# A four-layer decoder on one core: more constant products on TensorE, one product of L1Attn moved from GpSimd to VectorE, and a new order

## The chip, the core and the metric

One core of a Trainium2 chip runs the whole program. Its engines are TensorE (PE, with its weight loads shown as PEld), VectorE (DVE), ScalarE (ACT), GpSimd (POOL) and SyncE (SP), which only issues DMAs. The metric is the device time of one execution in microseconds (us).

## The reference

The input is x of 64 sequences x 64 tokens x 128 features in float32, with a context of the same shape and two masks. Twelve sublayers follow, each `x = x + f(layernorm(x), ...)`, three for each of four layers:

- layer 0: a gated linear scan (L0Attn), cross attention with 16 heads of 64 over the context (L0Xattn), a mixture of 8 experts with a capacity (L0Ffn)
- layer 1: a linear attention with decay (L1Attn), an mLSTM cell (L1Xattn), a ternary product (L1Ffn)
- layer 2: latent attention with 8 heads (L2Attn), masked attention with 16 heads (L2Xattn), a mixture of 8 experts, two for each token (L2Ffn)
- layer 3: attention with 16 heads and rotary positions (L3Attn), masked attention with one head (L3Xattn), a mixture of 8 experts (L3Ffn)

The change touches the inner recurrence of L1Attn. With state S (4 heads x 16 keys x 32 values), query r, key k, value v and decay w of a step:

```python
def step(S, xs):
    r_t, k_t, v_t, w_t = xs
    o_t = jnp.einsum('bhk,bhkv->bhv', r_t, S) + jnp.sum(r_t * bonus * k_t, -1, keepdims=True) * v_t
    S = S * w_t[..., None] + k_t[..., None] * v_t[..., None, :]
    return (S, o_t)
```

## The kernel before

Activations lie transposed: 128 features on the partitions, tokens along the free dimension, all in float32. The tokens are cut into 8 groups of 512 (8 sequences of 64). Two streams, 0 and 1, take one group each in each of four turns, and a group goes through all twelve sublayers before the next begins. A stream has buffers of its own (`tmp0` or `tmp1`, seen as slots t0 to t15 of 512 columns, and four PSUM banks).

Each sublayer is a class with one generator for each engine (`pe_program`, `act_program`, `dve_program`, `pool_program`, `sp_program`). A generator yields between steps; a step is one or a few instructions with their waits on semaphores. `alternate` writes an engine's instructions by taking steps from the two streams in turn: the strings in `RUNS` say how many steps of one stream, then of the other, and so on, one digit for each run (base 36). An engine executes what it was given in that order, so a waiting instruction holds up everything behind it on its engine, of either stream. The strings are constants laid out ahead of time.

On TensorE a second table, `WARM`, adds constant products between steps (`keep_warm`): three digits are the steps passed since the last place, the number of products, and the PSUM half and width. One such product multiplies a constant 128x128 matrix with 128 columns of constants into a bank that `SPARE` names as unused there. It waits for nothing and nobody reads what it writes. There are 854 products in 251 places. In the trace one product is two matmuls and two weight loads, since every float32 product here is recorded as two.

L1Attn expands the state over its 16x32 entries for each head: 16 steps of 512 columns, handled two at a time as p = 0 to 7 in four work areas (`WORK`). For each p: TensorE spreads the values (L2196, step `vb`), VectorE multiplies them with the keys (L2378, `kv`), VectorE scans along time (L2384, `scan`), GpSimd multiplies the scanned state with the queries (L2412, `rt`), and after every second p TensorE sums over the keys (L2204, `os`). For p of 4 and more, `kv` waits for the sums that free its work area. The scan's decay is copied once on GpSimd (L2407, `decay`), so that it covers two steps. Each of the products and scans is 128 partitions x 1024 (or 1008) elements, and there are 64 of each in the program (8 for each stream and turn).

## Time and profile before

| | |
|---|---|
| median of three runs | 2732.94 us (2731.76 to 2741.89) |
| the profiled execution, its own time | 2746.95 us |
| its span from first to last instruction | 2745.2 us |
| TensorE busy, share of the span | 2461.8 us, 90% |
| VectorE busy | 1551.3 us, 57% |
| ScalarE busy | 1221.2 us, 44% |
| GpSimd busy | 447.7 us, 16% |
| granted clock of TensorE, mean | 0.943 of full |
| constant products (L3239) | 269.1 us of TensorE's busy time, in 1708 matmuls |

TensorE's busy time holds the constant products too, so 90% is not the share of needed work. The granted clock is a mean over the span of two levels, full (2.4 GHz) and half (1.2 GHz). A window view gives busy time of each engine, then the granted clock (PEclk) of that stretch. Where two instructions of different engines contend, the wait of the one lies inside its recorded duration and counts as busy.

### The profile page before, as it was taken

To read this page: it belongs to the slowest core of one execution; us is meant where nothing else is said; L and a number is where in the kernel's file an instruction comes from. 1 tells how busy PE (TensorE), PEld (TensorE's weight loads), DVE (VectorE), ACT (ScalarE), POOL (GpSimd) and SP (SyncE) were. 2 spreads that over 40 slices of the span, in tenths; PEclk is the share of its full clock that TensorE was granted. 3 is DMA by queue.
4 is the path that set the end of the run, shared out by engine and by line. 5 is a ranking of instruction groups with operands and counts; after the bars stand their busy time and mean duration, and the time that the engine had idled before them with its cause. 6 is when DMAs were issued, how large, how long until landed. Compare 5 with 4: busy or idle time off the path is not lost.

```text
span 2745.2 us, 56028 instructions
## 1 busy us (share of the span) xinstructions
PE 2461.8 (90%) x23694; PEld 1622.1 (59%) x23694; DVE 1551.3 (57%) x3302; ACT 1221.2 (44%) x2086; POOL 447.7 (16%) x319
## 2 busy tenths in 40 slices
PE   4999799988999989988999997988899998898888
PEld 2575355876557345577655734567655674556855
DVE  2435956446543676644654387563565439665366
ACT  2345155454344515455343543445544352454642
POOL 0001511121000251122000044012100006201220
PEclk9999999799999999899899999999999999998989
DMA  6000000462000000064200000016400000001700
GB/s 243 1 2 1 1 9 8 141 203 83 14 5 1 1 1 10 8 195 156 79 15 1 1 1 5 6 50 209 164 23 7 2 1 0 1 3 65 264 21 9
DMA packets 62010, 137.79 MB, mean 50 GB/s; under 512 B 16192, under 2 KB 32704, under 8 KB 60864
## 3 DMA queue, kind: packets, MB, share of 16 engines
q1 hardware_dynamic: 57232, 121.56, 13.4%
q0 software_dynamic: 4384, 10.36, 1.1%
q8 instruction: 188, 3.08, 0.5%
q10 hardware_dynamic: 144, 2.29, 0.2%
q14 instruction: 62, 0.51, 0.1%
HBM read 118.05 MB, written 16.12 MB: 49 GB/s over the span
## 4 chain that ended last, share of the span: by engine, by line
PE 57%; DVE 19%; issue 6%; DMA 5%; ACT 5%; POOL 4%; SPq 2%; DVEq 0%; ACTq 0%
PE psum L232 3%; DMA moe_weights<-expert_d 3%; PE psum L2512 3%; PE psum L238 3%; DVE tmp L2384 3%; PE psum L556 2%; PE psum L3239 2%; PE psum L534 2%; PE psum L517 2%; PE psum L496 2%; PE psum L904 2%; PE psum L567 2%; PE psum L915 2%; PE psum L1494 2%; DVE tmp L2378 2%
## 5 line engine op out<-in xcount | busy, mean ns | idle before, releaser
L3239 PEld LDWEIGHTS psum<-consts 128*128 128x128 f32 x1708 | 233.9, 206 | 96.3 <-issue 94.0
L3239 PE MATMUL psum<-consts 128*128 128x128 f32 x1708 | 269.1, 301 | 0.0
L2512 PE MATMUL psum<-tmp,moe_weights 128*128 128x128 f32 x1440 | 192.6, 286 | 39.3 <-DMA moe_weights<-expert_d 35.4
L2512 PEld LDWEIGHTS psum<-tmp,moe_weights 128*128 128x128 f32 x1440 | 179.2, 200 | 49.7 <-issue 43.8
L2412 POOL TENSOR_TENSOR tmp<-tmp 128x1024 f32<-128x1024 f32 x64 | 170.3, 2665 | 151.4 <-DVE tmp L2384 151.4
L2384 DVE TENSOR_TENSOR_SCAN tmp<-tmp 128x1024 f32<-128x1024 f32 x64 | 176.5, 2762 | 0.9
L261 ACT ACTIVATE tmp<-psum 128x512 f32<-128x512 f32 x104 | 62.0, 596 | 206.8 <-PE psum L232 206.8
L203 ACT ACT_TABLE_LOAD x105 | 134.7, 1283 | 20.4 <-PEq L3292 18.6
L1555 ACT COPY tmp<-psum 128x512 f32<-128x512 f32 x128 | 74.6, 584 | 132.2 <-PE psum L1481 132.0
L238 PE MATMUL psum<-tmp,consts 128*128 128x512 f32 x208 | 116.0, 645 | 10.9 <-ACT tmp L261 10.7
L1536 ACT ACTIVATE tmp<-tmp 128x512 f32<-128x512 f32 x128 | 80.6, 630 | 97.4 <-DVE tmp L1612 96.3
L1494 PEld LDWEIGHTS psum<-vbd,tmp 128*64 128x64 f32 x2048 | 79.1, 153 | 59.7 <-ACT tmp L1555 40.5
L232 PE MATMUL psum<-x,consts 128*128 128x512 f32 x176 | 102.2, 665 | 11.3 <-DVE x L2400 3.9
L2407 POOL COPY tmp<-tmp 128x512 f32<-128x512 f32 x8 | 9.9, 1241 | 626.2 <-ACT tmp L2310 626.2
L1494 PE MATMUL psum<-vbd,tmp 128*64 128x18 f32 x2048 | 92.2, 225 | 17.2 <-ACT tmp L1555 16.9
L2773 POOL DMA_INDIRECT sorted<-tmp,at_row x64 | 62.7, 980 | 262.4 <-DVE tmp L2691 110.0
L2543 PE MATMUL psum<-moe_weights,tmp 128*128 128x128 f32 x720 | 98.3, 289 | 5.0 <-DMA moe_weights<-expert_d 3.1
L1481 PE MATMUL psum<-consts,tmp 128*128 128x128 f32 x512 | 92.0, 309 | 11.9 <-ACT vbd L1546 7.1
L534 PEld LDWEIGHTS psum<-tmp 64*64 64x64 f32 x2048 | 70.1, 134 | 54.6 <-issue 44.2
L1449 PE MATMUL psum<-tmp 32*64 32x256 f32 x1024 | 93.0, 436 | 9.9 <-DVE tmp L1612 5.4
L1650 POOL TENSOR_TENSOR tmp<-tmp,consts 128x512 f32<-128x512 f32 x64 | 67.3, 1082 | 200.4 <-DVE tmp L1785 152.6
L2543 PEld LDWEIGHTS psum<-moe_weights,tmp 128*128 128x128 f32 x720 | 92.1, 203 | 11.2 <-issue 7.6
(410 smaller groups left out, 5206.8 us busy)
## 6 DMA issues: line engine op xcount, KB each, us to landing
moe_weights<-expert_d SPq DMA_DIRECT2D x120, 384.0 KB, 4.2
moe_weights<-expert_d SPq DMA_DIRECT2D x120, 192.0 KB, 3.3
moe_weights<-moe_d SPq DMA_DIRECT2D x4, 4120.0 KB, 12.3
results<-tmp SPq DMA_DIRECT2D x24, 256.0 KB, 3.1
tmp<-sorted SPq DMA_DIRECT2D x8, 512.0 KB, 3.7
tmp<-sorted SPq DMA_DIRECT2D x8, 448.0 KB, 4.5
weights<-weights_d SPq DMA_DIRECT2D x1, 2243.0 KB, 25.3
weights<-weights_d ACTq DMA_DIRECT2D x1, 2232.0 KB, 15.6
```

The source lines that it names most:

```text
L203: eng.preload_act_table_set("natural_log_exp_and_others")
L232: eng.matmul(self.centred(s), k.const("centre"), k.b(self.src, s), start=True, stop=True)\
L238: eng.matmul(k.psum[s][self.banks[1]][:], k.const("mean"), k.b(self.rstd, s), start=True, stop=True)\
L534: mm = eng.matmul(k.psum[s][0][b * T:(b + 1) * T, h * T:(h + 1) * T], k.b(f"t{9 + h // 2}", s, half)[:, at:at + T], k.b(f"t{5 + h // 2}", ...
L1449: mm = eng.matmul(k.psum[s][odd][b * T:(b + 1) * T, 0:256], k.b("t5", s, rows)[:, at:at + T], k.wide(s, 7, 4, rows)[:, (2 * t + b) * 256:( ...
L1481: mm = eng.transpose(k.psum[s][2][:, p * 128:(p + 1) * 128], self.exps(s, j)[:, p * 128:(p + 1) * 128], k.const("ident"))
L1494: mm = eng.matmul(k.psum[s][3][b * T:(b + 1) * T, half * 72 + p * 18:half * 72 + (p + 1) * 18], k.b("t12", s)[:, p * 128 + b * T:p * 128 + ...
L2384: eng.tensor_tensor_scan(w, k.wide(s, 12, 2), w, 0.0, ALU.mult, ALU.add)\
L2412: eng.tensor_tensor(w, w, k.b("t3", s).unsqueeze(1).broadcast_to([128, 2, G]), ALU.mult)\
L2512: mm = eng.matmul(k.banks[s][:, at:at + 128], self.up(name, q, j, c), self.turned(self.EACH * q + j), start=True, stop=True)
L2543: mm = eng.matmul(k.psum[s][3][:, 256 + j * 128:384 + j * 128], self.hidden(q)[:, at:at + 128], self.part("w2", q, j)[:, c * 128:(c + 1) * ...
L3239: eng.matmul(bank[:, 0:columns], k.const("centre"), k.c[:, 0:columns], start=True, stop=True)
```

## The change

Three things are changed.

1. `rt`, the product of the scanned state with the queries, is on VectorE (`dve_queries`). `rt` of p-1 stands between `kv` and `scan` of p. L1Attn has no GpSimd program any more; `decay` is a copy on ScalarE, right behind `wd`. TensorE's key sums wait for VectorE's semaphore.
2. `WARM` holds 1654 constant products in 388 places. Counted by the sublayer at whose step they stand: L1Attn 331 before and 577 now, L1Xattn 29 and 84, L1Ffn 79 and 111, L2Attn 69 and 136, L2Xattn 106 and 211, L2Ffn 100 and 200, L3Attn 82 and 167; L0Attn 15 and 26, L0Xattn 7 and 36, L0Ffn 26 and 42, L3Xattn 6 and 21, L3Ffn 4 and 43.
3. The strings of `RUNS` are new for all five engines. Of the diff one line or two of each table are shown.

```diff
--- before.py
+++ after.py
@@ -2169,11 +2169,11 @@
                                         "g", "bonus"]
                              + [a for p in n for a in [f"vb{p}"] + ([f"os{(p - 3) // 2}"] if p in (3, 5, 7) else [])] + ["os3"]
                              + [*GroupNorm.PE, "y"])
-        self.act = self.steps("l1a_act", [*Norm.ACT, "w1", "x1", "x1e", "r", "ww1", "ks", "ew", "wd", "vs", "silu", *GroupNorm.ACT])
+        self.act = self.steps("l1a_act", [*Norm.ACT, "w1", "x1", "x1e", "r", "ww1", "ks", "ew", "wd", "decay", "vs", "silu", *GroupNorm.ACT])
         self.dve = self.steps("l1a_dve", [*Norm.DVE, "delta", "delta0", "lerp"] + [f"{a}{j}" for j in range(5) for a in ("m", "in")]
-                              + ["zeros", "rbk", "clear", "bv"] + [f"{a}{p}" for p in n for a in ("kv", "scan")]
+                              + ["zeros", "rbk", "clear", "bv"]
+                              + [a for p in n for a in [f"kv{p}"] + ([f"rt{p - 1}"] if p else []) + [f"scan{p}"]] + ["rt7"]
                               + ["o", "gn", "gnw", "gated", "x"])
-        self.gps = self.steps("l1a_gps", ["decay"] + [f"rt{p}" for p in n])
         self.norm = Norm(core, self)
         self.gn = GroupNorm(core, self, "t6", lambda eng: eng.wait_ge(self.dve.sem, self.dve.at("o")), "centre_v", "mean_v")
 
@@ -2262,10 +2262,10 @@
             self.pe_spread(eng, p)
             yield
             if p in (3, 5, 7):
-                eng.wait_ge(u.gps.sem, u.gps.at(f"rt{p - 2}"))
+                eng.wait_ge(u.dve.sem, u.dve.at(f"rt{p - 2}"))
                 self.pe_key_sums(eng, (p - 3) // 2)
                 yield
-        eng.wait_ge(u.gps.sem, u.gps.at("rt7"))
+        eng.wait_ge(u.dve.sem, u.dve.at("rt7"))
         self.pe_key_sums(eng, 3)
         yield
         yield from self.gn.pe(eng)
@@ -2309,6 +2309,9 @@
         eng.wait_ge(u.dve.sem, u.dve.at("zeros"))
         eng.activation(late, early, ACT.Exp, scale=-1.0).then_inc(u.act.sem, u.act.one("wd"))
         yield
+        eng.wait_ge(u.act.sem, u.act.at("wd"))
+        eng.copy(k.b("t13", s), k.b("t12", s)).then_inc(u.act.sem, u.act.one("decay"))
+        yield
         eng.wait_ge(u.pe.sem, u.pe.at("v"))
         eng.wait_ge(u.act.sem, u.act.at("wd"))
         eng.copy(k.b("t8", s), k.psum[s][2][:]).then_inc(u.act.sem, u.act.one("vs"))
@@ -2369,21 +2372,21 @@
         eng.wait_ge(u.act.sem, u.act.at("vs"))
         eng.tensor_tensor(k.b("t2", s), k.b("t8", s), k.psum[s][0][:], ALU.mult).then_inc(u.dve.sem, u.dve.one("bv"))
         yield
-        step = lambda ap: ap.rearrange("p (o b t) -> p o b t", o=2, t=T)
         for p in range(self.STEPS // 2):
-            w = k.wide(s, self.WORK[p % 4], 2)
-            eng.wait_ge(u.pe.sem, u.pe.at(f"vb{p}"))
-            if p >= 4:
-                eng.wait_ge(u.pe.sem, u.pe.at(f"os{p // 2 - 2}"))
-            eng.tensor_tensor(step(w)[:, :, :, 1:T], early("t9").unsqueeze(1).broadcast_to([128, 2, NB, T - 1]),
-                              step(k.banks[s][:, 0:2 * G])[:, :, :, 0:T - 1], ALU.mult).then_inc(u.dve.sem, u.dve.one(f"kv{p}"))
-            yield
+            self.dve_keys(eng, p)
+            yield
+            if p:
+                self.dve_queries(eng, p - 1)
+                yield
             eng.wait_ge(u.dve.sem, u.dve.at(f"kv{p}"))
             if p == 0:
-                eng.wait_ge(u.gps.sem, u.gps.at("decay"))
+                eng.wait_ge(u.act.sem, u.act.at("decay"))
+            w = k.wide(s, self.WORK[p % 4], 2)
             eng.tensor_tensor_scan(w, k.wide(s, 12, 2), w, 0.0, ALU.mult, ALU.add)\
                .then_inc(u.dve.sem, u.dve.one(f"scan{p}"))
             yield
+        self.dve_queries(eng, 7)
+        yield
         eng.wait_ge(u.pe.sem, u.pe.at("os3"))
         eng.tensor_tensor(k.b("t6", s), k.b("t2", s), k.psum[s][2][:], ALU.add).then_inc(u.dve.sem, u.dve.one("o"))
         yield
@@ -2400,18 +2403,22 @@
         eng.tensor_tensor(k.b("x", s), k.b("x", s), k.psum[s][0][:], ALU.add).then_inc(u.dve.sem, u.dve.one("x"))
         yield
 
-    def pool_program(self, eng):
-        k, u, s = self.k, self, self.s
-        eng.wait_ge(u.act.sem, u.act.at("wd"))
-        eng.wait_ge(u.dve.sem, u.dve.at("zeros"))
-        eng.tensor_copy(k.b("t13", s), k.b("t12", s)).then_inc(u.gps.sem, u.gps.one("decay"))
-        yield
-        for p in range(self.STEPS // 2):
-            w = k.wide(s, self.WORK[p % 4], 2).rearrange("p (o n) -> p o n", o=2)
-            eng.wait_ge(u.dve.sem, u.dve.at(f"scan{p}"))
-            eng.tensor_tensor(w, w, k.b("t3", s).unsqueeze(1).broadcast_to([128, 2, G]), ALU.mult)\
-               .then_inc(u.gps.sem, u.gps.one(f"rt{p}"))
-            yield
+    def dve_keys(self, eng, p):
+        k, u, s = self.k, self, self.s
+        step = lambda ap: ap.rearrange("p (o b t) -> p o b t", o=2, t=T)
+        early = per_batch(k.b("t9", s))[:, :, 0:T - 1].unsqueeze(1).broadcast_to([128, 2, NB, T - 1])
+        eng.wait_ge(u.pe.sem, u.pe.at(f"vb{p}"))
+        if p >= 4:
+            eng.wait_ge(u.pe.sem, u.pe.at(f"os{p // 2 - 2}"))
+        eng.tensor_tensor(step(k.wide(s, self.WORK[p % 4], 2))[:, :, :, 1:T], early,
+                          step(k.banks[s][:, 0:2 * G])[:, :, :, 0:T - 1], ALU.mult).then_inc(u.dve.sem, u.dve.one(f"kv{p}"))
+
+    def dve_queries(self, eng, p):
+        k, u, s = self.k, self, self.s
+        w = k.wide(s, self.WORK[p % 4], 2).rearrange("p (o n) -> p o n", o=2)
+        eng.wait_ge(u.dve.sem, u.dve.at(f"scan{p}"))
+        eng.tensor_tensor(w, w, k.b("t3", s).unsqueeze(1).broadcast_to([128, 2, G]), ALU.mult)\
+           .then_inc(u.dve.sem, u.dve.one(f"rt{p}"))
 
 
 def add_expert(k, u, gate, eng, e, product, bank):
@@ -3169,47 +3176,51 @@
...
 RUNS = dict(
-    sp="1141c111211h331141c1321h331151c2211h2112114171424818111111",
...
-    pool="1161383322112211612117332211221151483322112211512111163322111111")
...
+    sp="1171a2211h331141c1321h331141c111211h211211113211611222114515111111",
...
+    pool="014322112211332211221133221122113322111111")
...
```

On VectorE, in L1Attn of the first turn (tmp0 and psum0 are of stream 0, tmp1 of stream 1; 128x16x63 is the product with the keys, `SCALAR_TENSOR_TENSOR ... 128x1024` the scan), there stood before:

```order
L2378 TENSOR_TENSOR tmp1<-tmp1,psum1 128x16x63
L2384 SCALAR_TENSOR_TENSOR tmp1<-tmp1 128x1024
L2378 TENSOR_TENSOR tmp1<-tmp1,psum1 128x16x63
L2388 TENSOR_TENSOR tmp0<-tmp0,psum0 128x512
L2384 SCALAR_TENSOR_TENSOR tmp1<-tmp1 128x1024
L2378 TENSOR_TENSOR tmp1<-tmp1,psum1 128x16x63
L2384 SCALAR_TENSOR_TENSOR tmp1<-tmp1 128x1024
L1082 TENSOR_TENSOR tmp0<-psum0,tmp0 128x512
L2378 TENSOR_TENSOR tmp1<-tmp1,psum1 128x16x63
```

and in the changed kernel there stands, where L2413 is the product with the keys, L2420 the product with the queries and L2385 the scan:

```order
L2385 SCALAR_TENSOR_TENSOR tmp0<-tmp0 128x1024
L2385 SCALAR_TENSOR_TENSOR tmp1<-tmp1 128x1024
L2413 TENSOR_TENSOR tmp0<-tmp0,psum0 128x16x63
L2413 TENSOR_TENSOR tmp1<-tmp1,psum1 128x16x63
L2420 TENSOR_TENSOR tmp0<-tmp0 128x1024
L2420 TENSOR_TENSOR tmp1<-tmp1 128x1024
L2385 SCALAR_TENSOR_TENSOR tmp0<-tmp0 128x1024
L2385 SCALAR_TENSOR_TENSOR tmp1<-tmp1 128x1024
L2420 TENSOR_TENSOR tmp0<-tmp0 128x1024
L2413 TENSOR_TENSOR tmp1<-tmp1,psum1 128x16x63
L2420 TENSOR_TENSOR tmp1<-tmp1 128x1024
```

Each stream's scan has now a product with the queries between itself and the product with the keys, and the two streams' scans alternate where before one stream's went alone.

On TensorE, in L2Xattn of stream 1 in the second turn (L1481 turns a head's exponentials, L1494 multiplies them with the values, L1449 makes the next scores, L3239 is the constant product), there stood before:

```order
L1481 MATMUL psum1<-consts,tmp1 128x128 x4
L3239 MATMUL psum0<-consts 128x128
L1494 MATMUL psum1<-vbd1,tmp1 64x18 x8
L1467 MATMUL psum1<-weights,tmp1 64x64 x4
L1449 MATMUL psum1<-tmp1 64x256 x4
L3239 MATMUL psum0<-consts 128x128
L1481 MATMUL psum1<-consts,tmp1 128x128 x4
L3239 MATMUL psum0<-consts 128x128 x2
L1494 MATMUL psum1<-vbd1,tmp1 64x18 x8
```

and now (L3250 is the constant product):

```order
L1481 MATMUL psum1<-consts,tmp1 128x128 x4
L3250 MATMUL psum0<-consts 128x128 x4
L1494 MATMUL psum1<-vbd1,tmp1 64x18 x8
L1467 MATMUL psum1<-weights,tmp1 64x64 x4
L1449 MATMUL psum1<-tmp1 64x256 x4
L3250 MATMUL psum0<-consts 128x128
L1481 MATMUL psum1<-consts,tmp1 128x128 x4
L3250 MATMUL psum0<-consts 128x128 x4
L1494 MATMUL psum1<-vbd1,tmp1 64x18 x8
```

The matmuls are the same and in the same order; ahead of L1494 one or two constant products have become four.

## Rows read from the trace of the kernel before

**Rows 1.** The page, parts 1 and 2: busy time of each engine, and TensorE's granted clock.

```profile
PE 2461.8 (90%) x23694; PEld 1622.1 (59%) x23694; DVE 1551.3 (57%) x3302; ACT 1221.2 (44%) x2086; POOL 447.7 (16%) x319
...
PEclk9999999799999999899899999999999999998989
```

**Rows 2.** The page, part 4: the chain that ended last, shares by engine.

```profile
PE 57%; DVE 19%; issue 6%; DMA 5%; ACT 5%; POOL 4%; SPq 2%; DVEq 0%; ACTq 0%
```

**Rows 3.** Busy time in L1Attn's four stretches; columns in the first line.

```profile
core 0: us, PE busy (x) PEld busy (x) DVE busy (x) ACT busy (x) POOL busy (x), PEclk, DMA share, GB/s
252.60:349.30 96.70, 79.63 (x532) 33.61 (x532) 90.26 (x77) 26.06 (x35) 48.17 (x21) 0.93 0.00 1
924.60:1019.90 95.30, 80.56 (x487) 39.28 (x488) 87.95 (x76) 25.55 (x32) 51.49 (x21) 0.96 0.00 1
1594.30:1693.10 98.80, 81.67 (x578) 39.24 (x577) 88.95 (x77) 26.61 (x35) 52.21 (x21) 0.91 0.00 1
2262.80:2360.30 97.50, 86.22 (x510) 43.66 (x512) 86.71 (x76) 25.81 (x33) 56.29 (x21) 0.91 0.00 1
sum 388.30, PE 328.09 PEld 155.79 DVE 353.87 ACT 104.03 POOL 208.16; mean PE 82.02 PEld 38.95 DVE 88.47 ACT 26.01 POOL 52.04
```

**Rows 4.** Busy time in two stretches of the same instructions, columns as in rows 3.

```profile
473.10:517.00 43.90, 41.92 (x320) 31.72 (x320) 24.20 (x88) 14.29 (x28) 7.86 (x8) 0.61 0.30 96
1152.10:1185.50 33.40, 29.41 (x320) 21.07 (x320) 23.40 (x88) 14.31 (x28) 7.87 (x8) 0.95 0.30 94
```

**Rows 5.** Timeline, second and first turn: constant products at either clock.

```profile
962.47 3.20 PEld L3239 LDWEIGHTS psum<-consts 128*128 128x128 f32 x28 [0.76 <-issue]
...
484.83 1.91 PE L3239 MATMUL psum<-consts 128*128 128x128 f32 x8
```

**Rows 6.** Timeline of L2Xattn's heads, second turn: products, and the matmul behind them.

```profile
1299.22 0.75 PEld L3239 LDWEIGHTS psum<-consts 128*128 128x128 f32 x6
...
1300.17 0.55 PEld L1494 LDWEIGHTS psum<-vbd,tmp 128*64 128x64 f32 x16 [0.20 <-ACT tmp L1555]
...
1301.72 0.53 PEld L3239 LDWEIGHTS psum<-consts 128*128 128x128 f32 x4
...
1302.67 0.43 PEld L1494 LDWEIGHTS psum<-vbd,tmp 128*64 128x64 f32 x12 [0.42 <-ACT tmp L1555]
```

**Rows 7.** Busy time in a stretch of L0Xattn, third turn, columns as in rows 3.

```profile
1460.00:1496.00 36.00, 35.57 (x576) 23.98 (x576) 15.65 (x44) 14.34 (x26) 0.00 (x0) 1.00 0.01 2
```

**Rows 8.** Groups of instructions by line and shape: busy, mean ns, idle before.

```profile
L2384 DVE TENSOR_TENSOR_SCAN tmp<-tmp 128x1024 f32<-128x1024 f32 x64 | 176.5, 2762 | 0.9
L2412 POOL TENSOR_TENSOR tmp<-tmp 128x1024 f32<-128x1024 f32 x64 | 170.3, 2665 | 151.4 <-DVE tmp L2384 151.4
...
L2378 DVE TENSOR_TENSOR tmp<-tmp,psum 128x1008 f32<-128x1008 f32 x64 | 75.6, 1186 | 8.8 <-PE psum L2196 8.7
...
L1612 DVE TENSOR_TENSOR tmp<-tmp,small 128x512 f32<-128x512 f32 x64 | 44.7, 698 | 1.3
```

**Rows 9.** Timeline of VectorE, third turn: start, us, what.

```profile
1644.07 3.69 DVE L2384 TENSOR_TENSOR_SCAN tmp<-tmp 128x1024 f32<-128x1024 f32 x1
...
1655.46 2.28 DVE L2384 TENSOR_TENSOR_SCAN tmp<-tmp 128x1024 f32<-128x1024 f32 x1
...
1658.24 1.19 DVE L2378 TENSOR_TENSOR tmp<-tmp,psum 128x1008 f32<-128x1008 f32 x1
1659.47 2.86 DVE L2384 TENSOR_TENSOR_SCAN tmp<-tmp 128x1024 f32<-128x1024 f32 x1
1662.25 1.17 DVE L2378 TENSOR_TENSOR tmp<-tmp,psum 128x1008 f32<-128x1008 f32 x1
...
1667.41 1.19 DVE L2378 TENSOR_TENSOR tmp<-tmp,psum 128x1008 f32<-128x1008 f32 x1
```

**Rows 10.** Timeline of all engines in the same place: GpSimd's product.

```profile
1647.84 2.36 POOL L2412 TENSOR_TENSOR tmp<-tmp 128x1024 f32<-128x1024 f32 x1 [2.23 <-DVE tmp L2384]
...
1649.38 2.97 DVE L2384 TENSOR_TENSOR_SCAN tmp<-tmp 128x1024 f32<-128x1024 f32 x1
```

More of the change, by code:

```diff
@@ new lines @@
+    pe="021231122221214142415111411112314121114341141223141314321112111212242311212151111151321215111114131121512122"
+        "321223151111121112111123117113111411133141611133212112416223144223213111314121113112311221111232281h71312111"
+        "222271cf1414145213221121i12111111211111112121213244631212212212212113161413122445312122122122131231214143415"
+        "151111231413121111121112112426112121711122511212131114131131411111211112212113121314111212333121311212131213"
+        "1131316111332212234562311133242131113132113241311111111121242a1e728281de1214254314223111h1211111121111111212"
+        "121324463121221221221211316141415152233243314241121141511316141415251514131424151512211121123241121214111312"
+        "316123112113322215111621221142311222121111231112212161211111122111122611236111221124213111313211324131111111"
+        "1121242a1e728281de1214254314223111h1111224112213141311131311132111111121311121211211124441424121111121123121"
+        "314131424115143415151111231413141415361121218112324112121411131231211111113121233222151116111122124131121313"
+        "12131131316111331113331111111481111211241214213211211111311152133113131113131113112416f324231111111111312111"
+        "111121121d8112211431321211111323113112321111111212111111122111312111124438",
@@ new lines @@
+    dve="021344433143a12263113324142112331331911111b1132315181511443114a233116112121212111111112112111111111113151111"
+        "121331314211112511143111326131532123a524153232825111924111311132311332119111121211116411711121211121111f2211"
+        "21231519141b1515552214326131211131k1115153211322111111451b31a1111211511112111312155343314511531g111312211135"
+        "271421162512241132133151115181122143141815252221235152112132111161121212121211112112111112141111111432131141"
+        "331113111531123261315324233113211112233232348251114271112172112213341111511111111111113111113411711121211121"
+        "1119532c15142e14652115316132214111k1114153211322111111451b31a1111211511112111312155343314511711218111b214211"
+        "3124121111471532334111a111111116161311231414111d213113417352421111611212121212122111141111121331111111111111"
+        "121111111211113116344171113114212325231112233232348251114272317211221334111151111111111111311111341171112121"
+        "11211119532c15142e14652115316132214111k11141592112221411211211161911531111511193221113111233412331111i113121"
+        "1131242222331123211625123415329111516113531414111d2131135153724211115112121212121221141411111214322111111111"
+        "1123111311153112326131542324452111133111123412221111637341111161131211112112151111151834a112a1iz077112121111"
+        "31111111178131113112212522114111241115411441145322351111133211521631a1b31b1914",
```

57 lines of the change are left out of this document (19 added, 38 removed).

## The prediction

> **What bounds the kernel now.** I read four views, from the whole to the place. The page first [rows 1]: TensorE is busy for 2461.8 of 2745.2 us, and its clock row shows slices at 7 to 9 tenths all along. The chain that ended last [rows 2] puts 57% on TensorE and 19% on VectorE, so TensorE sets the end in most stages and VectorE in some. The windows say where these are. In L1Attn [rows 3], from the first product with the keys in stream 0 to the residual sum of stream 1, four stretches of 388.3 us in sum, VectorE is busy for 353.87 us (91%) and TensorE for 328.09 us with its constant products among them: there VectorE is the bound. Outside L1Attn, over 2745.2 - 388.3 = 2357 us, TensorE is busy for 2461.8 - 328.1 = 2134 us and idle for 223 us.
>
> The granted clock is 0.943 on the mean. With two levels, full and half, that is 2745.2 x 0.057 x 2 = 313 us at 1.2 GHz. The program holds a good experiment on what such time costs. Two stretches run the same instructions in the same order, from L2Xattn's end in stream 0 to its end in stream 1, in the first turn and in the second [rows 4]: 320 matmuls and 88 instructions of VectorE in both. The first took 43.90 us at a clock of 0.61, the second 33.40 us at 0.95. At half clock stood 43.9 x 0.39 x 2 = 34.2 us of the one and 33.4 x 0.05 x 2 = 3.3 us of the other. So 30.9 us more at half clock cost 10.5 us, 0.34 us for each. It is under a half, which pure TensorE work would lose, because at full clock TensorE waits for others in that time.
>
> **Term 1, the clock.** 1654 constant products in place of 854 keep TensorE at work where it waited. I take it that 3/4 of the 313 us go and about 75 us stay: the places go from 251 to 388, and the heads' steps of L2Xattn, in which the slow stretch of rows 4 lies, have four products where one or two stood (the second pair of order pieces). The rest stays where TensorE waits for nothing but its own small matmuls. 238 x 0.34 = -81 us. The ends: nothing, if the half-clock stretches stay, and 313 x 0.5 = -156 us if all go and TensorE is the bound in each.
>
> **Term 2, what the products cost.** One product takes 3.20 / 14 = 0.229 us at full clock (28 weight loads are 14 products) and 1.91 / 4 = 0.48 us at half [rows 5]. There are 800 more. Of these 246 stand in L1Attn, where TensorE idles for VectorE: nothing. Of the other 554, the 444 in L1Xattn, L1Ffn, L2Attn, L2Xattn, L2Ffn and L3Attn are 102 us, against 223 us of idle time. In the heads' steps the product group ended, and the matmul behind it then waited for ScalarE: three products left 0.20 us, two left 0.42 us [rows 6]. A group of four, 0.92 us, so overruns the wait by 0.03 us, which is nothing. I cost the 444 at nothing, hidden by these waits; should a wait be shorter in the new order, each costs its 0.23 us. The 110 in L0Attn, L0Xattn, L0Ffn, L3Xattn and L3Ffn have no such cover, since there TensorE is busy for 35.57 of 36 us [rows 7]: 110 x 0.229 = +25 us. The ends are 0 and 554 x 0.229 = +127 us.
>
> **Term 3, the products with the queries on VectorE.** The trace has no product of two operands in SBUF over 1024 columns on VectorE. From below stands the product with the keys, 1186 ns for 1008 columns [rows 8], so 1.205 us for 1024; from above twice the product of 512 columns, 2 x 0.698 = 1.40 us. The first has the same width and one fixed cost, and I take 1.21: 64 x 1.21 = +77 us of VectorE. The formula of the Trainium skill (VectorE: DVE Perf Modes, The TRN2 errata) gives 1.224 us for it, and the sum would be 1 us more by it; no row here has the operation.
>
> Against that, GpSimd leaves VectorE alone. A scan takes 2.28 us where no GpSimd instruction runs beside it, and 2.86 to 3.69 where one does [rows 9]; GpSimd began at 1647.84 for 2.36 us, the scan of 1649.38 lasted 2.97 us and ended 2.15 us after GpSimd had [rows 10]. The mean is 2762 ns [rows 8], so 64 x 0.48 = -31 us. Other two-operand instructions of VectorE in the four stretches are slowed by it too: I put them at a fifth of the scans' relief, -6 us, an estimate. Net on VectorE +40 us, 10 us in each turn. In these stretches VectorE is the bound, so it stands in the path in full: nothing hides it but the 34 us in which VectorE idles in them, and those are waits inside each stream's own chain, which stays. The order moves some work of the neighbours into L1Attn (streams that alternate, first pair of order pieces), but it brings its own time of VectorE. I take +40 us. The ends: 0, and +77 if nothing is relieved.
>
> GpSimd's copy of the decay (8 times) goes to ScalarE, which is busy for 26 of 97 us there [rows 3]: nothing. Key sums, x end and DMA queues keep their places relative to their sublayers: nothing. That the order is new as a whole I cost at 0, with 15 us to both sides: it is the part that rows can't price.
>
> **The sum.** -81 + 25 + 40 = -16 us. Against the profiled execution, 2746.95, that is 2731. Its time is 14 us over the median of the three runs, so against the median, 2732.94, it is 2717 us, 0.6% less.
>
> **Rivals.**
> *A: the move costs nothing, and the clock is all gain.* Where one stream scans alone, VectorE's cycle is already as long as it will be. From product to product it is 4.01 and 5.16 us, 4.59 on the mean [rows 9], since the scan stands still until GpSimd's product of the p before has ended. In the new kernel it is 1.19 + 1.21 + 2.28 = 4.68 us. Then term 3 is 64 x 0.09 = +6 us and the sum -81 + 25 + 6 = -50: 2683 us. The Trainium skill states the mechanism (SBUF — State Buffer, Who interferes with whom): a VectorE instruction with two inputs in SBUF and a GpSimd instruction that reads SBUF shut each other out for their whole length. The trace agrees with it [rows 9, 10]; by it alone every scan would bear the rest of GpSimd's 2.36 us. Against the rival: where both streams are at work VectorE fills that time with the other's work, the mean scan bears 0.48 us and not 1.1, and 91% busy leaves no room for 77 us more.
> *B: the products overrun their waits, and the kernel is slower.* The place is the heads' steps of L2Xattn and L3Attn and the experts of L2Ffn. Four products fill a wait to 0.03 us, so any wait that is 0.2 us shorter pushes the matmul behind it, and with it the chain from TensorE over ScalarE and VectorE back to TensorE; at half clock a product costs 0.48 and a group of four 1.9 us. If 250 of the 444 stand in the path at 0.229 us, that is +57 us: -16 + 57 = +41, 2774 us. It decides, against no change, from 70 of them on (16 / 0.229). For it speak rows 6, against it the 223 us of idle time.
> *C: the clock doesn't follow.* The half-clock time falls only to 200 us, since it also comes where TensorE is busy without a pause (41.92 of 43.90 us in rows 4). Then term 1 is 113 x 0.34 = -38, the sum +27: 2760 us. For it: the slow stretch had constant products too. Against: they are twice as many now.
>
> **How the numbers follow.** The forecast has 0.42, A 0.17, B 0.18, C 0.18, anything else 0.05. A measurement of this kernel can tell about 0.5%, 14 us, from no change: faster is below 2719, slower above 2747. The forecast, 2717 with 25 us to both sides, gives 0.23 to faster, 0.15 to the same and 0.04 to slower. A gives 0.16 to faster; B 0.14 to slower and 0.03 to the same; C 0.11 to slower and 0.06 to the same. With the rest split that is 0.43 faster, 0.27 the same, 0.30 slower. The likeliest case alone ranges from 2692 to 2742. The range for 8 in 10 takes in most of A below and of C and B above: 2672 to 2772.
>
> **What would show it.** Term 1: a mean granted clock of 0.985 or more; under 0.965 it is C. Term 2: idle time of a few tenths still ahead of L1494, and L0Xattn's stretch longer by its products; no idle time ahead of L1494, and steps of a head that are longer at full clock, are B. Term 3: scans at 2.28 us throughout, products with the queries near 1.21, and the four stretches of L1Attn longer by 10 us each with VectorE over 90% busy; stretches as long as before are A. The forecast is wrong if the order has lengthened another stage, which would show as a stage at full clock with the same instructions that takes longer.

## The result: 0.5% slower, not 0.6% faster

| | before | changed |
|---|---|---|
| median of 20 runs each, on one chip | 2735.3 us | 2750.2 us |
| ratio of the runs, 95% interval | | 1.0046 [1.0029, 1.0063] |
| the profiled execution, its own time | 2746.95 us | 2751.74 us |
| time at half clock, 2 x (1 - mean clock) x span | 313 us | 187 us |
| the four L1Attn stretches | 388.3 us | 431.1 us |
| rest of the span | 2356.9 us | 2318.8 us |

The ratio is +13 us; between the two profiled executions it is +5 us. The page of the changed kernel, parts 1 and 2, against [rows 1]:

```profile
PE 2564.4 (93%) x25294; PEld 1762.6 (64%) x25294; DVE 1577.1 (57%) x3366; ACT 1227.5 (45%) x2094; POOL 275.4 (10%) x247
...
PEclk9999999999999999999999898999999989899999
```

Part 4, the chain that ended last, by engine and by line, against [rows 2]:

```profile
PE 63%; DVE 17%; DMA 5%; issue 5%; ACT 4%; POOL 4%; SPq 1%; DVEq 0%; ACTq 0%; POOLq 0%
PE psum L3250 7%; PE psum L232 3%; PE psum L2519 3%; PE psum L238 3%; PE psum L534 2%; PE psum L556 2%; PE psum L517 2%; PE psum L904 2%; DMA moe_weights<-expert_d 2%; DVE tmp L2385 2%; PE psum L915 2%; PE psum L567 2%; PE psum L507 2%; PE psum L496 2%; POOL tmp L2786 2%
```

L3250 is the constant product, and it heads the list: 7% of the chain passes through matmuls that nobody reads. Of the kernel before, the same row has 2%:

```profile
PE psum L232 3%; DMA moe_weights<-expert_d 3%; PE psum L2512 3%; PE psum L238 3%; DVE tmp L2384 3%; PE psum L556 2%; PE psum L3239 2%; PE psum L534 2%; PE psum L517 2%; PE psum L496 2%; PE psum L904 2%; PE psum L567 2%; PE psum L915 2%; PE psum L1494 2%; DVE tmp L2378 2%
```

This is the first place to look when filler is added: a filler that costs nothing has little or no share in it.

The windows of the four L1Attn stretches of the changed kernel, against [rows 3]:

```profile
core 0: us, PE busy (x) PEld busy (x) DVE busy (x) ACT busy (x) POOL busy (x), PEclk, DMA share, GB/s
247.60:348.00 100.40, 93.97 (x614) 52.80 (x616) 95.69 (x93) 27.24 (x34) 7.51 (x4) 0.97 0.00 1
918.30:1024.10 105.80, 99.71 (x752) 57.80 (x752) 97.22 (x97) 28.50 (x38) 7.57 (x4) 0.97 0.00 1
1590.90:1706.10 115.20, 101.70 (x730) 58.62 (x730) 99.84 (x102) 33.20 (x46) 10.69 (x4) 0.90 0.01 1
2273.70:2383.40 109.70, 99.20 (x738) 57.91 (x738) 97.75 (x98) 30.61 (x41) 10.65 (x4) 0.92 0.00 1
sum 431.10, PE 394.58 PEld 227.12 DVE 390.50 ACT 119.55 POOL 36.42; mean PE 98.65 PEld 56.78 DVE 97.63 ACT 29.89 POOL 9.11
```

TensorE is now as busy there (394.58) as VectorE (390.50). Before it had 60.2 us of idle time in them (388.3 - 328.09). The stretches hold 587 products now and 304 before (the same windows for L3250 and L3239 alone: 1174 and 608 matmuls, busy for 155.58 and 94.63 us). So the added products took 61 us of TensorE's time, as much as all of that idle time. TensorE still idles for 36.5 us, in stretches that are 43 us longer.

The groups of VectorE, against [rows 8]:

```profile
L2385 DVE TENSOR_TENSOR_SCAN tmp<-tmp 128x1024 f32<-128x1024 f32 x64 | 145.8, 2283 | 0.1
L2420 DVE TENSOR_TENSOR tmp<-tmp 128x1024 f32<-128x1024 f32 x64 | 77.6, 1216 | 0.0
L2413 DVE TENSOR_TENSOR tmp<-tmp,psum 128x1008 f32<-128x1008 f32 x64 | 75.9, 1190 | 6.8 <-PE psum L2196 6.8
```

The scan is 2283 ns (2264 to 2293 over all 64) and the product with the queries 1216 ns: both prices were right. The Trainium skill's formula (VectorE: DVE Perf Modes, The TRN2 errata) gave 1.224 us for the product, 0.008 above the measured mean.

The timeline of VectorE in the third turn, where the place of [rows 9] now lies; no scan is stretched any more:

```profile
1677.03 2.26 DVE L2385 TENSOR_TENSOR_SCAN tmp<-tmp 128x1024 f32<-128x1024 f32 x1
...
1680.58 1.19 DVE L2413 TENSOR_TENSOR tmp<-tmp,psum 128x1008 f32<-128x1008 f32 x1
1681.70 1.21 DVE L2420 TENSOR_TENSOR tmp<-tmp 128x1024 f32<-128x1024 f32 x1
...
1685.14 2.28 DVE L2385 TENSOR_TENSOR_SCAN tmp<-tmp 128x1024 f32<-128x1024 f32 x1
```

The stretch of the second line of [rows 4] stands at full clock in the second and in the third turn, with 23 more products in it (366 matmuls, 320 before), and takes 33.0 us. Before it took 33.40 in the second turn, at 0.95. The slow stretch of the first turn has no twin any more: from 472.90 to 528.30 us the changed kernel has 499 matmuls, at a clock of 0.94.

```profile
1149.90:1182.90 33.00, 32.19 (x366) 24.80 (x364) 23.59 (x88) 14.29 (x28) 7.83 (x8) 1.00 0.29 89
1827.20:1860.20 33.00, 32.19 (x366) 24.80 (x364) 23.59 (x88) 14.29 (x28) 7.83 (x8) 1.00 0.31 93
```

**A measure used below: the delay behind products.** For each group of products I took the start of the needed matmul behind it, less the later of two times: the start of the group, and the last semaphore that this matmul waited for. Its sum is 56.5 us before (30.7 in the L1Attn stretches) and 110.7 us in the changed kernel (50.3 in them). Which semaphore came last is inferred from the trace: a second count by the same rule gives 59 and 128 us, so the sums are good to some 15%. One such place, in the timeline of the changed kernel, fourth turn:

```profile
2291.57 1.04 PE L2219 MATMUL psum<-tmp,weights 128*32 128x512 f32 x2
...
2292.54 2.50 PE L3250 MATMUL psum<-consts 128*128 128x128 f32 x20
2292.65 0.59 ACT L2284 ACTIVATE tmp<-psum 32x512 f32<-32x512 f32 x1 [6.05 <-PE psum L2219]
...
2294.97 1.12 PE L2223 MATMUL psum<-tmp,weights 32*128 32x512 f32 x2
```

L2223 needs the tanh of L2284, which ended at 2293.24. Ten products stand ahead of it, and it starts at 2294.97, 1.73 us late. This place is not a scan of the stream in front. It is the other stream's preparation for its own scans, a chain from TensorE to ScalarE and back, interleaved with them.

### The profile page after: what moved, and what is told of

The parts are those of the page before. It is cut to its first block, busy times and chain, and to the rows that moved or that the text cites. A ratio compares the mean times of both kernels' runs of the same rounds, so it can differ in the third digit from the quotient of the medians.

```text
span 2749.9 us, 59220 instructions
## 1 busy us (share of the span) xinstructions
PE 2564.4 (93%) x25294; PEld 1762.6 (64%) x25294; DVE 1577.1 (57%) x3366; ACT 1227.5 (45%) x2094; POOL 275.4 (10%) x247
## 3 DMA queue, kind: packets, MB, share of 16 engines
q10 hardware_dynamic: 144, 2.29, 0.2%
## 4 chain that ended last, share of the span: by engine, by line
PE 63%; DVE 17%; DMA 5%; issue 5%; ACT 4%; POOL 4%; SPq 1%; DVEq 0%; ACTq 0%; POOLq 0%
PE psum L3250 7%; PE psum L232 3%; PE psum L2519 3%; PE psum L238 3%; PE psum L534 2%; PE psum L556 2%; PE psum L517 2%; PE psum L904 2%; DMA moe_weights<-expert_d 2%; DVE tmp L2385 2%; PE psum L915 2%; PE psum L567 2%; PE psum L507 2%; PE psum L496 2%; POOL tmp L2786 2%
## 5 line engine op out<-in xcount | busy, mean ns | idle before, releaser
L3250 PEld LDWEIGHTS psum<-consts 128*128 128x128 f32 x3308 | 412.5, 194 | 127.4 <-issue 123.8
L3250 PE MATMUL psum<-consts 128*128 128x128 f32 x3308 | 464.0, 285 | 0.0
L2385 DVE TENSOR_TENSOR_SCAN tmp<-tmp 128x1024 f32<-128x1024 f32 x64 | 145.8, 2283 | 0.1
L1262 POOL TENSOR_SCALAR tmp<-tmp,consts 128x512 f32<-128x512 f32 x8 | 30.5, 3815 | 1066.5 <-DVE tmp L1217 1066.5
L1494 PEld LDWEIGHTS psum<-vbd,tmp 128*64 128x64 f32 x2048 | 71.2, 139 | 43.2 <-ACT tmp L1555 24.8
L248 DVE TENSOR_TENSOR h<-psum,tmp 128x512 f32<-128x512 f32 x72 | 49.6, 689 | 78.4 <-ACT tmp L270 78.0
L2634 DVE COPY tmp<-psum 128x256 f32<-128x256 f32 x64 | 26.1, 407 | 112.7 <-PE psum L2550 112.1
L1494 PE MATMUL psum<-vbd,tmp 128*64 128x18 f32 x2048 | 83.9, 215 | 6.7 <-ACT tmp L1555 6.5
L2628 DVE TENSOR_TENSOR tmp<-tmp,psum 128x768 f32<-128x768 f32 x64 | 57.7, 903 | 55.8 <-PE psum L2519 55.7
L695 DVE TENSOR_SCALAR tmp<-psum 128x512 f32<-128x512 f32 x64 | 44.0, 690 | 78.8 <-PE psum L534 78.7
L1481 PE MATMUL psum<-consts,tmp 128*128 128x128 f32 x512 | 82.8, 286 | 5.3 <-ACT vbd L1546 3.6
```

The lines of the kernel that those rows point to most:

```text
L1481: mm = eng.transpose(k.psum[s][2][:, p * 128:(p + 1) * 128], self.exps(s, j)[:, p * 128:(p + 1) * 128], k.const("ident"))
L1494: mm = eng.matmul(k.psum[s][3][b * T:(b + 1) * T, half * 72 + p * 18:half * 72 + (p + 1) * 18], k.b("t12", s)[:, p * 128 + b * T:p * 128 + ...
L2385: eng.tensor_tensor_scan(w, k.wide(s, 12, 2), w, 0.0, ALU.mult, ALU.add)\
L3250: eng.matmul(bank[:, 0:columns], k.const("centre"), k.c[:, 0:columns], start=True, stop=True)
```

## The experiments

Each was timed beside the kernel before on one chip, five rounds. "Ratio" is to the kernel before, and differences between two kernels are taken from their ratios (0.1% is 2.7 us), since each batch has its own runs of before. Half-clock time is worked out as above, from the profiled execution of each kernel. Over all executions the medians are within 30 us of it but for two kernels, whose medians the text gives. No experiment came out faster than before by more than its interval.

| kernel | median us | ratio [95%] | half clock us | products |
|---|---|---|---|---|
| changed | 2750.2 | 1.0046 [1.0029, 1.0063] | 187 | 1654 |
| old order + move | 2757.3 | 1.0074 [1.0042, 1.0107] | 325 | 854 |
| new order, no move | 2754.9 | 1.0070 [1.0037, 1.0103] | 193 | 1654 |
| before, no products | 2853.1 | 1.0418 [1.0367, 1.0469] | 821 | 0 |
| changed, no products | 2906.2 | 1.0620 [1.0582, 1.0659] | 977 | 0 |
| changed, half | 2730.6 | 0.9986 [0.9960, 1.0011] | 251 | 936 |
| before, double | 2767.7 | 1.0113 [1.0076, 1.0151] | 195 | 1708 |
| old order, new products | 2862.0 | 1.0457 [1.0423, 1.0492] | 298 | 1591 |
| new order, old products | 2868.7 | 1.0493 [1.0444, 1.0542] | 545 | 803 |
| changed, trimmed | 2734.4 | 0.9987 [0.9958, 1.0016] | 263 | 1243 |
| before, trimmed | 2740.0 | 1.0002 [0.9981, 1.0024] | 366 | 705 |
| changed, half in L1Attn | 2734.0 | 0.9988 [0.9965, 1.0011] | 197 | 1391 |
| changed, half outside | 2743.6 | 1.0022 [0.9993, 1.0051] | 236 | 1199 |
| no move, half in L1Attn | 2734.2 | 0.9982 [0.9960, 1.0005] | 213 | 1391 |
| changed, none in L1Attn | 2768.9 | 1.0098 [1.0060, 1.0137] | 359 | 1077 |
| before, half in L1Attn | 2727.0 | 0.9978 [0.9947, 1.0009] | 293 | 711 |
| changed, none in the dense five | 2765.4 | 1.0096 [1.0059, 1.0132] | 261 | 1486 |
| old order + move, half in L1Attn | 2748.3 | 1.0067 [1.0035, 1.0099] | 313 | 711 |
| before, half in L1Attn, double in the dense five | 2731.1 | 0.9993 [0.9965, 1.0021] | 311 | 769 |

### The move alone, in both orders

```diff
+            if p:
+                self.dve_queries(eng, p - 1)
             yield
             eng.wait_ge(u.dve.sem, u.dve.at(f"kv{p}"))
             if p == 0:
-                eng.wait_ge(u.gps.sem, u.gps.at("decay"))
+                eng.wait_ge(u.act.sem, u.act.at("decay"))
...
+            if p == 7:
+                self.dve_queries(eng, 7)
             yield
```

> The kernel before, with its order and its 854 products, but with the products with the queries and the decay copy moved off GpSimd (each right behind the product with the keys of the next p, as in the changed kernel). Theory (the move is right as predicted, term 3, and the miss is in the clock): about 40 us slower than before, near 2775, scans at 2.28 us, the four L1Attn stretches longer by some 10 us each. Rival 1 (the move is nearly free and the new order or the products lost the time): under 2750. Rival 2 (the move costs more than its net VectorE time unless the order is made for it): above 2790.

Measured: +20 us (11 to 29), half of what the theory had said and over the 2750 of rival 1, so neither fits. The L1Attn stretches grew from 388.3 to 405.0 us, and VectorE's time in them from 353.87 to 381.68:

```profile
sum 405.00, PE 328.81 PEld 152.78 DVE 381.68 ACT 108.61 POOL 30.21; mean PE 82.20 PEld 38.20 DVE 95.42 ACT 27.15 POOL 7.55
```

So the move brings 28 us of VectorE's busy time there, not 40, and the stretches are 17 us longer. Over the whole program VectorE is 26.1 us busier (1577.4 against 1551.3). By the durations of its instructions it is +77.9 us for the products with the queries, -30.7 for the scans and -13 for all others together, where I had put 6. The remaining -8 us are no relief: recorded durations of instructions in a row overlap a little, busy time counts the overlap once, and there are 64 instructions more.

```diff
             if p:
-                self.dve_queries(eng, p - 1)
                 yield
...
-        self.dve_queries(eng, 7)
         yield
...
+    def pool_program(self, eng):
...
+            eng.wait_ge(u.dve.sem, u.dve.at(f"scan{p}"))
+            eng.tensor_tensor(w, w, k.b("t3", s).unsqueeze(1).broadcast_to([128, 2, G]), ALU.mult)\
+               .then_inc(u.gps.sem, u.gps.one(f"rt{p}"))
```

> The changed kernel, with its order and its 1654 products, but with the products with the queries and the decay copy back on GpSimd. Theory: the move's 40 us come back, near 2710, which is 25 us faster than before, with scans at 2.7 us again and the L1Attn stretches about 10 us shorter each. Rival 1 (the move is nearly free, the new order or the products lost the time): above 2735.

Measured: 1.0070 against 1.0046, so nothing came back, as the rival had said. The theory that the move's 40 us were the loss fell here. The windows of its four stretches, in sum:

```profile
sum 431.80, PE 395.07 PEld 228.12 DVE 356.24 ACT 116.59 POOL 205.07; mean PE 98.77 PEld 57.03 DVE 89.06 ACT 29.15 POOL 51.27
```

They are as long as with the move. VectorE has 75.6 us of idle time in them (431.8 - 356.24), against 34.4 before, and the move puts 34 us into it. So the stretches are long for other reasons. The new order lays more of the neighbours' work into them: of VectorE there are 326 instructions in them in place of 306, of TensorE 1660 needed matmuls in place of 1499 (all matmuls less two for each product). And the products there are nearly twice as many; with half of them at L1Attn's steps (below) the four stretches are 416.5 us, still 28 more than before.

The same comparison in both orders with half of the products at L1Attn's steps:

```diff
         number, s = at.get(sum(done), (0, 0))
+        if less[run][done[run]]:
+            number = (number + 1) // 2
```

> The new order with the products with the queries and the decay copy on GpSimd, and half of the products at L1Attn's steps (577 become 314). Its twin with the move took 2734. If the surplus products had covered the move's cost: 2722 or less. If the move is free in this order (its own 77 us of VectorE are paid for by the scans' relief and by idle time): within 6 us of 2734 or above.

> The old order with the move and half of the products at L1Attn's steps. Without the move it took 2727, with the move and all products 2757. If the 20 us are the order's (each product with the queries stands between two scans of its stream, where the old order did not plan for it): 2740 to 2755. If the products had made them: within 6 us of 2727.

In the new order the move costs 2 us (0.9988 with it, 0.9982 without), which can't be told from nothing. In the old order it costs 24 us (1.0067 and 0.9978, intervals that don't touch). So the surplus products had not covered it: the cost of the move belongs to the order.

### No products at all

```diff
-WARM = ("710211120150230110z00z00z00i50140z00g101b0i701602a02605918314812e11111b11111q11613126l03309411412211d1131ba0"
+WARM = ""
```

> The kernel before without any constant product (854 left out). Their delays, about 56 us by the trace of before, go; the time at half clock rises above 316 us. Theory (each us at half clock costs 0.34 us): if it doubles to 650 us, +114 - 56, so near 2790. Rival (the products pay little for what they cost): within 15 us of 2735.

> The changed kernel without any constant product (1654 left out). Against the kernel before without products it shows the move and the order alone. Theory: the move +40, the order 0 to -20, so 20 to 40 us slower than that kernel. Rival (the order itself has lengthened a stage): over 55 us slower. Against the changed kernel it shows what the products are worth there: theory, the clock gives back at least as much as the 110 us of delays, so not faster than 2750.

Measured: 4.2% and 5.7% slower than with them; the half-clock time rises to 821 and 977 us. The clock row of the changed kernel without products:

```profile
PEclk9996778787998778788899887879879977785958
```

The products are worth having. What they buy falls fast. The first 854 took away 508 us of half-clock time in the old order, the first 936 took 726 us in the new one (0.8 us for each), the next 718 only 64 us (0.09 for each).

In the old order the price of 0.34 held: 508 x 0.34 less the 56.5 us of delays gives 116 us, and 4.2% is 114 us. The expected 2790 was missed because the half-clock time rose to 821 us and not to 650. The changed kernel without products is 55 us over the other one, where the theory had 20 to 40 and the rival over 55. Over all their executions it has some 110 us more at half clock (medians of 964 and 854 us; 156 between the two profiled ones), which is 37 us at 0.34. About 18 us are left for the order and the move together, no more than the intervals of the two ratios leave open.

### Fewer, more, and misplaced products

```diff
-        for _ in range(number):
+        for _ in range((number + 1) // 2):
```

> The changed kernel with about half of the products at each of its 388 places (936 in place of 1654). Without any it took 2906, with all 2750. Theory O (the new order has lengthened stages; products pay for themselves, less and less): 2765 to 2785, half-clock time 300 to 400 us. Theory P (the surplus of products costs what the clock gives; the order is innocent): 2725 to 2745.

```diff
-        for _ in range(number):
+        for _ in range(2 * number):
```

> The kernel before with twice the products at each of its 251 places (1708). Theory O: the clock gains some 50 us x 0.34 and the longer groups cost as much or more, since they are not spread: 2735 to 2760. Theory P: above 2760.

Measured: half of the products makes the changed kernel 16 us faster, level with before. Doubling them in the old order costs 31 us, though its clock is then at least as good as the changed kernel's: 195 us at half in the profiled execution, the slowest of its six, and a median of 147 us, where the changed kernel's median is 179. So the old order's clock could still be raised with filler, but the filler cost more than the clock gave: its line is 11% of the chain. Theory P held for both.

> The kernel before, its order and its GpSimd products kept, with the changed kernel's constant products set ahead of the same TensorE steps of the same stream (1591 of the 1654; for the rest no bank is free there). It stands against the new order without the move (2755), which has the same products at the same steps: the difference is the order alone. Theory O: half-clock time near 190 us, and 2715 to 2735. Theory P: 2750 or more.

> The changed kernel, its order and the move kept, with the products of the kernel before set ahead of the same TensorE steps (803 of the 854). Theory O: the order and the move lose 30 us or more at equal products, so 2765 to 2785. Theory P: within 10 us of the kernel before plus the 20 us of the move at most, 2735 to 2755.

In these two `WARM` alone was rewritten, so that each group stands ahead of the same step of the same stream as in the other kernel. They came out at 2862 us (106 above the new order without the move) and 2869 us. Theory O missed by 127 and 84 us. Theory P missed the second by 114; the first is inside its "2750 or more", but nothing in it foresaw such a loss. The products are 10% of the first one's chain:

```profile
PE psum L3242 10%; PE psum L2512 3%; PE psum L232 3%; PE psum L238 3%; DMA moe_weights<-expert_d 3%; PE psum L556 2%; PE psum L534 2%; PE psum L517 2%; PE psum L1449 2%; PE psum L496 2%; PE psum L904 2%; PE psum L567 2%; PE psum L2543 2%; PE psum L915 2%; PE psum L507 2%
```

Its delays are 280 us, against 132 in the new order with nearly the same products at the same steps (no move). The second one loses by the clock: 545 us at half, against 251 with a like number of the order's own products (changed, half), which is 100 us at 0.34 of the 139 between them. The wait that a group fills is made by what the other stream does at that place, so it belongs to one order of both streams. For this reason no run isolates the order from the products, and its own part stays an inference.

### Where the surplus costs

Each group cut by its delay in the trace, divided by 0.23 us (0.48 at half clock):

> The changed kernel with each group of products cut by what its trace shows as the delay of the matmul behind it (411 of 1654 products taken away, 1243 stay at 303 places). Theory P (the surplus is pure cost): the 110.7 us of delays fall to under 40, the half-clock time rises by less than 60 us, and the time is 2690 to 2720. Rival (the delays come back elsewhere, since the wait behind a group is set by the group before it, or the clock takes the gain back): 2735 or more.

> The kernel before cut in the same way (149 of its 854 products taken away, its delays of 56.5 us). Theory P: delays under 25 us, half-clock time 320 to 370 us, 2710 to 2730. Rival: 2735 or more. Against the trimmed changed kernel it shows what the order, the move and the remaining products are worth together.

The delays fell as meant, from 110.7 to 23.8 us and from 56.5 to 17.1. The times moved by -16 us and by nothing that can be measured, so theory P missed its range for both and the rival's is the nearer. The clock took some back (+76 and +53 us at half clock, 26 and 18 us at 0.34). By that sum the rest of the delays that went, some 45 and 20 us, were not in the path. A single trace's delays are not a price list.

Half of the products at L1Attn's steps only (the edit shown above), and half at the steps of all other sublayers:

```diff
+LESS = ("L0Attn", "L0Xattn", "L0Ffn", "L1Xattn", "L1Ffn", "L2Attn", "L2Xattn", "L2Ffn", "L3Attn", "L3Xattn", "L3Ffn",)
...
+            number = (number + 1) // 2
```

> The changed kernel with half of the products at L1Attn's steps only (577 become about 310), all others kept. I had costed products there at nothing. If that was right: 2750 or more. If they delay the matmuls on which VectorE waits (50.3 us of delays in these stretches): the stretches fall from 431 to 420 us or less, and 2730 to 2742.

> The changed kernel with L1Attn's products kept and half of those outside (1077 become about 630). Delays outside fall from 60 to 40 us, the half-clock time rises by 60 us x 0.34 = 20 us: no change, 2742 to 2758. If the products outside cost more than their delays show: below 2740.

263 products fewer at L1Attn's steps give back 16 us, as much as halving all of them did. 455 fewer outside give back 7, and there the intervals overlap, so that may be nothing. The windows of the L1Attn stretches with half of the products:

```profile
sum 421.30, PE 349.19 PEld 174.07 DVE 389.72 ACT 120.37 POOL 38.65; mean PE 87.30 PEld 43.52 DVE 97.43 ACT 30.09 POOL 9.66
```

VectorE's work is the same (389.72, and 390.50 with all products) and the stretches are 10 us shorter; the rest of the gain lies outside them and was not followed to its places. At the place shown above there are five products now, and L2223 starts 2.29 us after L2219 in place of 3.40:

```profile
2269.53 1.04 PE L2219 MATMUL psum<-tmp,weights 128*32 128x512 f32 x2 [0.47 <-DVE tmp L2349]
...
2270.51 1.38 PE L3255 MATMUL psum<-consts 128*128 128x128 f32 x10
2270.61 0.59 ACT L2284 ACTIVATE tmp<-psum 32x512 f32<-32x512 f32 x1 [6.25 <-PE psum L2219]
...
2271.82 1.12 PE L2223 MATMUL psum<-tmp,weights 32*128 32x512 f32 x2
```

With `number = 0` at L1Attn's steps of the changed kernel, and with half of them in the kernel before:

> The changed kernel with no product at L1Attn's steps (all 577 left out, the 1077 others kept). If the first half keeps the clock and only the second is surplus: half-clock time in L1Attn's four stretches rises from 65 to 150 us or more and the time to 2750 or more. If L1Attn's products pay nothing, since VectorE is the bound there and TensorE's clock hardly matters: 2735 or less.

> The kernel before with half of the products at L1Attn's steps (331 become 188). Its delays there, 30.7 us, halve. If these products cost more than they bring already in the old order: 2725 or less. If 331 was about the right number: 2732 to 2745.

None at all is 30 us slower than half: the first half pays and the second costs. The sum of its stretches' windows is 449.2 us. They have 153 us more at half clock and are 28 us longer than with half of the products. That is 0.18 us for each, and a lower bound, since the delays behind the products went at the same time. That it is less than the 0.34 of [rows 4] because VectorE carries much of the path here is likely and not shown. In the old order halving gave -0.22% (-0.53 to +0.09), which is not told from nothing.

The dense sublayers:

```diff
+BARE = ("L0Attn", "L0Xattn", "L0Ffn", "L3Xattn", "L3Ffn",)
...
+        if bare[run][done[run]]:
+            number = 0
```

> The changed kernel without the 168 products at the steps of L0Attn, L0Xattn, L0Ffn, L3Xattn and L3Ffn (1486 stay). By my term 2 each stands in the path at full clock with 0.23 us: 168 x 0.23 = 39 us less of delay, the half-clock time may rise by 30 us (+10): 2715 to 2730. Rival (the places were chosen where TensorE does wait, or the clock needs them): 2745 or more.

```diff
+        number = (number + 1) // 2 if less[run][done[run]] else 2 * number if more[run][done[run]] else number
```

> The kernel before with half of the products at L1Attn's steps (331 become 188) and twice those at the steps of L0Attn, L0Xattn, L0Ffn, L3Xattn and L3Ffn (58 become 116). If the products there pay as in the changed kernel (168 of them 15 us): 2715 to 2724, faster than before. If not: 2725 to 2735.

Without the 168 products in the five dense sublayers the changed kernel is 14 us slower, not 20 to 35 us faster. The delays fell by 11 us only (110.7 to 99.9), and the half-clock time rose by 74 us, 25 us at 0.34: 25 - 11 = 14. Doubling the 58 of the old order did nothing that can be measured.

## Why the prediction was wrong, step by step

The forecast was -16 us; the ratio says +13. Two of its three terms failed by their size, and the third, which seemed right at first because the stretches grew as forecast, failed too.

**Term 1, the clock: mis-sized, -81 predicted, -43 measured at the same rate.** The step that failed is "3/4 of the 313 us go and about 75 us stay". The time at half clock fell to 187 us: 126 us went, not 238. I had scaled with the number of products, but the first ones had taken the places where they work. What stays is in part not idle time. Windows of the changed kernel at the end of L0Ffn and in L1Attn, third turn:

```profile
1554.40:1561.20 6.80, 6.80 (x39) 4.20 (x39) 0.60 (x2) 6.71 (x13) 0.00 (x0) 1.00 0.01 2
1561.20:1581.70 20.50, 20.50 (x49) 10.26 (x49) 7.66 (x13) 6.71 (x14) 0.00 (x0) 0.50 0.00 0
1663.60:1670.40 6.80, 5.55 (x80) 2.65 (x72) 6.80 (x7) 1.89 (x3) 0.00 (x0) 1.00 0.00 0
1670.40:1694.30 23.90, 12.06 (x203) 8.64 (x204) 18.57 (x21) 1.69 (x2) 10.69 (x4) 0.50 0.01 2
...
2240.40:2264.30 23.90, 23.90 (x67) 14.43 (x66) 7.96 (x14) 7.25 (x17) 0.00 (x0) 0.50 0.00 1
```

In the first pair TensorE was busy for 6.80 of 6.80 us ahead of the fall and for 20.50 of 20.50 us at half clock. The last line is the same place in the fourth turn, 23.90 us busy throughout; the two are 44 of the 187 us. Only the second pair has idle time that filler could use. The Trainium skill (TensorE: Matmul & The Clock Gate, Part 1: The HAM clock gate) says that activity releases the throttle and an idle array brings it back; by the profile's busy time, in which the ends of matmuls are modelled, the first pair does not fit it. The condition of rival C, a fall to 200 us only, came true.

**Term 2, the products: +25 predicted, about +45.** "246 stand in L1Attn, where TensorE idles for VectorE: nothing" is the step that failed most: 263 of the products there cost 16 us net. The idle time was real, 60 us, but the new products took as much as all of it, and the other stream's preparation runs through TensorE in the same stretches. I had compared the sum of products with the sum of idle time for the 444 outside and not for these: 246 x 0.229 = 56 us against 60 would have shown that no room was left. Of the 455 taken away outside, 7 us net came back with 49 us more at half clock; at 0.34 that puts the products themselves at 7 + 17 = 24 us, 29 for the 554 added. 16 + 29 = 45 us, an inference from two runs, one of whose differences is not clear of noise. The "110 x 0.229 = +25 us" for the dense sublayers had the wrong sign: without the 168 that the changed kernel has there it was 14 us slower. [rows 7] shows TensorE full at full clock in one stretch, which does not say so of the places where the products stand. That they keep the clock for what follows fits the 74 us more at half clock and was not followed from place to place. The heads' steps, where rival B had its place, held: the twin stretch is not longer, and of the matmuls behind ScalarE's exponentials (L1494) the weight loads still idle for 24.8 us in sum (40.5 before). So B's mechanism came, at another place and smaller.

**Term 3, the move: +40 predicted, 0 in the new order, +20 to +24 in the old.** The step that failed is "it stands in the path in full". The stretches did grow by 43 us (3.7, 10.5, 16.4 and 12.2, where I had 10 each), and I would have called the term right if the kernel without the move had not shown the same 431.8 us: that agreement was luck. The durations were right; the net was +26 us of busy time and not +40. "Nothing hides it but the 34 us in which VectorE idles" was taken from the old order, and the new one has 75.6 us. The stretch was no measure of the move, since work of the neighbours entered it. Rival A's result (the move costs almost nothing) came true, but in the old order, where its mechanism was argued, the move did cost.

**The order, 0 ± 15.** -43 + 45 + 0 = +2 us, and the rest of the +13 stays with the order and with the spread of the runs. It is not isolated, and its cause stays open.

What of the signs I had named: the mean clock of 0.966 was between my 0.985 and C's 0.965; L1494 still waits; scans and products had their durations. L0Xattn's stretch was not compared. None of these told the move from the order. Only taking it back did.

## What to carry to other kernels

Filler has a falling return and a rising price: take the share of the filler's line in the chain of waits (2% before, where halving it in L1Attn gave nothing that can be measured; 7% here, where it gave 16 us), and where it heads the list, halve it first. Compare idle time and filler for each stretch, also where another engine is the bound, since the other stream's work goes through the same queue. Never transfer filler, or the cost of a moved instruction, from one order to another: the waits belong to the order (nearly the same products made the old order 106 us slower than the new one), and a stretch that grew by the predicted amount proves nothing until the part is taken back alone.

## What the runs showed of the hardware

- GpSimd's product beside VectorE lengthens the scan from 2283 to 2645 ns in the same order (no move), and also slows VectorE's other instructions, by 13 us in sum in the old order (before against old order + move). The Trainium skill's rule (SBUF — State Buffer, Who interferes with whom) on VectorE instructions with two inputs in SBUF agrees with the scans; how much each bears depended on the order, 2762 ns before and 2645 ns here.
- The granted clock fell also behind a stretch in which TensorE was busy for 6.80 of 6.80 us, and stayed at half for 20.50 us of busy time without a pause (23.90 us in the fourth turn).
- A microsecond at half clock cost about 0.3 us over the program. Without products, 508 us more at half clock went with a profiled execution 86 us longer and 56.5 us of delays gone (142 / 508 = 0.28); by the ratio and the medians of all executions it is (114 + 56.5) / 545 = 0.31. Executions of one and the same kernel differ in clock and time with no edit between them. A straight line through them rises by 0.26 us for each (118 executions of the kernel before) and by 0.42 us (20 of the changed one). In L1Attn it was 0.18 or more (153 us more at half clock, stretches 28 us longer).
